# The normalized input kept as two fp16 parts in an attention kernel with a routed gate

### What is the reference?

```python
xn = layernorm(x)
q = xn @ wq                                   # 8 heads of 128
k = (xn @ wk_down) @ wk_up                    # 2 heads, latent of 32
v = (xn @ wv_down) @ wv_up
s = softmax(causal(q @ k.T * 128 ** -0.5)) @ v @ wo
sel = argmax(softmax(gelu(xn[:, -1] @ Wp1 + bp1) @ Wp2 + bp2))
y = gelu(xn @ W1[sel] + b1[sel]) @ W2[sel] + b2[sel]
out = x + s * silu(xn + 0.3 * (y @ Wo + bo))
```

### Which lines change?

The transposed input is read from PSUM by ScalarE twice (an f32 copy to xT, and an fp16 copy into the store) and by VectorE once (the fp16 remainder, into the store). The store takes the place of xnT_all in the same bytes. The weights of values, keys and queries are split into fp16 parts as well, and each f32 product becomes three fp16 products: high by high, high by low, low by high. The values' products of a sequence move behind the transposes of the next one in TensorE's order. The scale of the queries, which the exponential applied, is now split: its root is multiplied into the key weights and the rest stays in A, so that the exponential has no scale; the unit of the maximum's row changes from 16 to 4096.

```diff
 ACT, step1
-                b = s - 3
+                b = s - 2
...
-                    act.wait_ge(xT_ok, b + o + 1)
-                    nc.scalar.copy(xnT_all[:, bass.ds(b + o, 1), :].rearrange("p o t -> p (o t)"), xT[:, b % 2, :]).then_inc(xT_kept, 1)
+                    if b >= 2:
+                        act.wait_ge(h_ps, b + o - 1)
+                    act.wait_ge(xT_ps, b + o + 1)
+                    nc.scalar.copy(xT[:, b % 2, :], bank[(0, 6)[b % 2]][:, 0:T]).then_inc(xT_ok, 1)
+                    nc.scalar.copy(stored(b, o, 0), bank[(0, 6)[b % 2]][:, 0:T]).then_inc(xT_hi_ok, 1)
+                b = s - 3
+                if live(b, looped):
                     act.wait_ge(v_ps, b + o + 1)
 ACT, step2
-                    nc.scalar.activation(probs[:, t, :], bank[4 + t % 2][:, :], ACT.Exp, scale=s_unit[:, 0, t // 3:t // 3 + 1]).then_inc(exp_ok, 1)
+                    nc.scalar.activation(probs[:, t, :], bank[4 + t % 2][:, :], ACT.Exp).then_inc(exp_ok, 1)
 DVE, step1
-                    dve.wait_ge(xT_ps, b + o + 1)
-                    if b >= 2:
-                        dve.wait_ge(h_ps, b + o - 1)
-                        dve.wait_ge(xT_kept, b + o - 1)
-                    nc.vector.tensor_copy(xT[:, b % 2, :], bank[(0, 6)[b % 2]][:, 0:T]).then_inc(xT_ok, 1)
+                    dve.wait_ge(xT_hi_ok, b + o + 1)
+                    nc.vector.tensor_tensor(stored(b, o, 1), bank[(0, 6)[b % 2]][:, 0:T], stored(b, o, 0), ALU.subtract).then_inc(xT_lo_ok, 1)
 DVE, set-up
-            nc.vector.tensor_copy(wvd[:, :], bank[7][:, 256:256 + G * L]).then_inc(wvd_ok, 1)
+            nc.vector.tensor_copy(wvd_parts[:, 0, :], bank[7][:, 256:256 + G * L]).then_inc(wv_step, 1)
+            dve.wait_ge(wv_step, 5)
+            nc.vector.tensor_tensor(wvd_parts[:, 1, :], bank[7][:, 256:256 + G * L], wvd_parts[:, 0, :], ALU.subtract).then_inc(wvd_ok, 1)
...
+                dve.wait_ge(kq_dve, 13)
+                nc.vector.tensor_copy(A_parts[:, 0, :], A[:, :])
+                nc.vector.tensor_copy(wkd_parts[:, 0, :], wkd[:, :]).then_inc(parts_step, 1)
+                dve.wait_ge(parts_step, 1)
+                nc.vector.tensor_tensor(A_parts[:, 1, :], A[:, :], A_parts[:, 0, :], ALU.subtract)
+                nc.vector.tensor_tensor(wkd_parts[:, 1, :], wkd[:, :], wkd_parts[:, 0, :], ALU.subtract).then_inc(parts_step, 1)
 PE, step1
-                    if b >= 2:
-                        pe.wait_ge(v_kept, b + o - 1)
-                    for j in range(TB):
-                        last = mm(bank[(1, 7)[b % 2]][:, G * L * j:G * L * (j + 1)], xT[:, b % 2, 128 * j:128 * j + 128], wvd[:, :],
-                                  start=True, stop=True)
-                    last.then_inc(v_ps, 1)
...
                     if b >= 2:
-                        pe.wait_ge(xT_ok, b + o - 1)
+                        pe.wait_ge(xT_lo_ok, b + o - 1)
...
                     last.then_inc(xT_ps, 1)
+                b = s - 3
+                if live(b, looped):
+                    made = count(pe, b + o + 1, looped)
+                    pe.wait_ge(pool_const, 2)
+                    pe.wait_ge(xT_lo_ok, made)
+                    if b >= 2:
+                        pe.wait_ge(v_kept, b + o - 1)
+                    for j in range(TB):
+                        at = bank[(1, 7)[b % 2]][:, G * L * j:G * L * (j + 1)]
+                        hi, lo = (stored(b, o, i)[:, 128 * j:128 * j + 128] for i in range(2))
+                        mm(at, hi, wvd_parts[:, 0, :], start=True, stop=False)
+                        mm(at, hi, wvd_parts[:, 1, :], start=False, stop=False)
+                        last = mm(at, lo, wvd_parts[:, 0, :], start=False, stop=True)
+                    last.then_inc(v_ps, 1)
 PE, step2
+                def products(at, weights, columns, b):
+                    mm(at, weights[:, 0, columns], stored(b, o, 0), start=True, stop=False)
+                    mm(at, weights[:, 0, columns], stored(b, o, 1), start=False, stop=False)
+                    return mm(at, weights[:, 1, columns], stored(b, o, 0), start=False, stop=True)
...
-                    mm(k_bank(b, looped)[0:G * L, 0:T], wkd[:, :], xnT(b), start=True, stop=True).then_inc(k_ps, 1)
+                    products(k_bank(b, looped)[0:G * L, 0:T], wkd_parts, slice(0, G * L), b).then_inc(k_ps, 1)
...
-                        last = mm(bank[0][:, T * g:T * g + T], A[:, 128 * g:128 * g + 128], xnT(b), start=True, stop=True)
+                        last = products(bank[0][:, T * g:T * g + T], A_parts, slice(128 * g, 128 * g + 128), b)
```

More of the change, by code:

```diff
@@ L38, in layernorm_mla_attention_times_routed_ffn_gate @@
     MASKED = -1e30
-    M_UNIT = 16.0
+    M_UNIT = 4096.0
     TINY = 1e-20
@@ L57, in sem @@
             return ctx.enter_context(nc.semaphore(name))
-        xnT_all = sb("xnT_all", [128, B, T])
+        x_store = sb("x_store", [128, B * T])
+        xnT_parts = x_store[:, :].bitcast(f16).rearrange("p (b i t) -> p b i t", b=B, i=2)
         gate_all = sb("gate_all", [128, B, TB, D])
@@ L64, in layernorm_mla_attention_times_routed_ffn_gate @@
         wkd = sb("wkd", [128, G * L])
-        wvd = sb("wvd", [128, G * L])
+        A_parts = sb("A_parts", [128, 2, H * L], f16)
+        wkd_parts = sb("wkd_parts", [128, 2, G * L], f16)
+        wvd_parts = sb("wvd_parts", [128, 2, G * L], f16)
         U = sb("U", [128, G, D])
@@ L101, in layernorm_mla_attention_times_routed_ffn_gate @@
         b2o_row = flat[0:E, 4224:4224 + D]
-        flat2 = xnT_all[:, :, :].rearrange("p b t -> p (b t)")
+        flat2 = x_store[:, :]
         W2_sb = flat2[:, 0:2048].rearrange("p (e f h) -> p e f h", e=E, f=FB)
@@ L181, in layernorm_mla_attention_times_routed_ffn_gate @@
         eps_add, rstd_ok, xn_ok = sem("eps_add"), sem("rstd_ok"), sem("xn_ok")
-        xT_ps, xT_ok, xT_kept, xb_ok = sem("xT_ps"), sem("xT_ok"), sem("xT_kept"), sem("xb_ok")
+        xT_ps, xT_ok, xT_hi_ok, xT_lo_ok, xb_ok = sem("xT_ps"), sem("xT_ok"), sem("xT_hi_ok"), sem("xT_lo_ok"), sem("xb_ok")
         wsel_ld = [sem(f"wsel_ld{c}") for c in range(CYC)]
@@ L193, in layernorm_mla_attention_times_routed_ffn_gate @@
         s_ps, max_ok, mT_ps, m_row_ok = (sem(n) for n in ("s_ps", "max_ok", "mT_ps", "m_row_ok"))
-        kq_dve, kq_pe = sem("kq_dve"), sem("kq_pe")
+        kq_dve, kq_pe, kq_pool, parts_step = sem("kq_dve"), sem("kq_pe"), sem("kq_pool"), sem("parts_step")
         st_ps, exp_ok, causal_ok = sem("st_ps"), sem("exp_ok"), sem("causal_ok")
@@ L233, in layernorm_mla_attention_times_routed_ffn_gate @@
         LAGS2, FIRST2 = 9, 10
-        KQ_STEPS = 13
         KQ_READ = {4: 1, 6: 4, 8: 8}
@@ L269, in live, with stored @@
             return looped or 0 <= b < B
+        def stored(b, o, i):
+            return xnT_parts[:, bass.ds(b + o, 1), i, :].rearrange("p o t -> p (o t)")
         @block.sync
@@ L445, in step1 @@
                     last.then_inc(xb_ok, 1)
-            run(pool, step1, LAGS1, FIRST1, left=LEFT)
+            for s in range(FIRST1):
+                step1(s, 0, 0, False)
+                if s == 8:
+                    pool.wait_ge(kq_dve, 9)
+                    nc.gpsimd.tensor_tensor(a_unit[:, 1:2], a_unit[:, 0:1], neg_half[0:G, 0:1], ALU.pow).then_inc(kq_pool, 1)
+            run(pool, step1, LAGS1, FIRST1, begun=FIRST1, left=LEFT)
             def step2(s, o, w, looped):
@@ L540, in exponent @@
                         act.wait_ge(gate_ok, B)
-                        act.wait_ge(kq_dve, KQ_STEPS)
                     if b >= 1:
@@ L757, in query_units, with unit_roots @@
                 nc.vector.tensor_scalar(a_unit[:, 0:1], a_unit[:, 0:1], TINY, None, ALU.max).then_inc(kq_dve, 1)
-                dve.wait_ge(kq_dve, 9)
-                nc.vector.reciprocal(a_unit[:, 1:2], a_unit[:, 0:1]).then_inc(kq_dve, 1)
+            def unit_roots():
+                dve.wait_ge(kq_pool, 1)
+                nc.vector.tensor_tensor(a_unit[:, 0:1], a_unit[:, 0:1], a_unit[:, 1:2], ALU.mult).then_inc(kq_dve, 1)
                 dve.wait_ge(kq_dve, 10)
@@ L769, in scaled_queries @@
                 for g in range(G):
-                    last = nc.vector.tensor_scalar(A[:, 128 * g:128 * g + 128], A[:, 128 * g:128 * g + 128], s_unit[:, 1, g:g + 1], None, ALU.mult)
+                    nc.vector.tensor_scalar(A[:, 128 * g:128 * g + 128], A[:, 128 * g:128 * g + 128], s_unit[:, 1, g:g + 1], None, ALU.mult)
+                    last = nc.vector.tensor_scalar(wkd[:, L * g:L * g + L], wkd[:, L * g:L * g + L], s_unit[:, 0, g:g + 1], None, ALU.mult)
                 last.then_inc(kq_dve, 1)
+                dve.wait_ge(kq_dve, 13)
[4 more added lines that the diff above has]
+                nc.vector.tensor_tensor(wkd_parts[:, 1, :], wkd[:, :], wkd_parts[:, 0, :], ALU.subtract).then_inc(parts_step, 1)
             for s in range(3, FIRST1):
@@ L781, in _ @@
                 if s == 9:
+                    unit_roots()
                     scaled_queries()
@@ L979, in _ @@
                 if s % 2:
```

(18 more changed lines are left out.)

### What does the profiler show before the change?

How to read it: one execution, slowest core, us unless ns; L and a number is a source line. 1 busy time by engine, 2 the same in 40 slices (tenths; PEclk the granted TensorE clock), 3 DMA queues, 4 the chain that set the end, 5 groups by cost and what they waited for, 6 DMA issues and landing times.

```text
span 452.7 us, 14840 instructions
## 1 busy us (share of the span) xinstructions
PE 410.8 (91%) x4645; PEld 322.0 (71%) x4676; DVE 346.3 (76%) x853; ACT 333.5 (74%) x686; POOL 284.4 (63%) x363
## 2 busy tenths in 40 slices
PE   3788899999988899999999999999999999978884
PEld 2677788888854567777777777777777777766663
DVE  4064998888766688887888788888888788866773
ACT  2223466666651999889998999899998999887791
POOL 4023466666600668886788778886888778876622
PEclk9996999999996999999999999999999999998889
DMA  4704444444322231343332422424234333343011
GB/s 141 207 12 154 152 152 174 164 171 163 118 68 77 66 96 55 84 109 84 93 94 71 118 86 70 107 71 113 76 78 106 88 90 86 79 101 99 4 48 48
DMA packets 49400, 45.01 MB, mean 99 GB/s; under 512 B 5923, under 2 KB 38484, under 8 KB 49364
## 3 DMA queue, kind: packets, MB, share of 16 engines
q1 hardware_dynamic: 49364, 44.55, 34.3%
HBM read 11.80 MB, written 4.19 MB: 35 GB/s over the span
## 4 chain that ended last, share of the span: by engine, by line
PE 44%; DVE 18%; issue 16%; ACT 8%; DMA 4%; SPq 3%; POOL 3%; DVEq 1%; POOLq 1%; ACTq 0%
DVE neg_max L797 7%; PE bank L1053 6%; PE bank L1080 5%; PE bank L1008 4%; PE bank L1106 3%; PE bank L1105 3%; PE bank L1104 3%; ACT big L545 3%; ACT big L554 3%; PE bank L1084 3%; PE bank L1055 2%; DVE xn L811 2%; PE bank L1019 2%; PE bank L1081 2%; PE bank L876 2%
## 5 line engine op out<-in xcount | busy, mean ns | idle before, releaser
L466 POOL TENSOR_TENSOR big<-big 128x512 f16<-128x512 f32 x120 | 160.6, 1348 | 56.3 <-ACT big L554 53.1
L545 ACT ACTIVATE big<-bank,s_unit 128x512 f32<-128x512 f32 x192 | 130.9, 685 | 25.1 <-PE bank L1081 19.2
L797 DVE TENSOR_REDUCE neg_max<-bank 128x2 f32<-128x512 f32 (+1 forms) x192 | 130.1, 681 | 15.1 <-PE bank L1055 12.2
L554 ACT CAST big<-big 128x512 f16<-128x512 f32 x192 | 116.8, 612 | 6.3 <-POOL big L455 2.9
L1053 PE MATMUL bank<-k_stack,q_stack 96*128 96x128 f16 (+1 forms) x512 | 75.6, 251 | 10.7 <-DVE neg_max L797 5.4
L790 DVE TENSOR_TENSOR big<-big 128x512 f16<-128x512 f32 x72 | 71.0, 994 | 0.3 <-ACT big L554 0.2
L1104 PEld LDWEIGHTS bank<-v_w,big 128*128 128x128 f16 x768 | 61.0, 96 | 11.2 <-issue 2.3
L1104 PE MATMUL bank<-v_w,big 128*128 128x33 f16 x768 | 65.4, 178 | 2.7 <-DVE big L790 2.6
L1106 PE MATMUL bank<-v_w,big 128*128 128x33 f16 x768 | 65.3, 178 | 0.0
L1105 PE MATMUL bank<-v_w,big 128*128 128x32 f16 x768 | 65.3, 178 | 0.0
L455 POOL TENSOR_SCALAR_AFFINE_SELECT big<-big 128x512 f32<-128x512 f32 x64 | 41.7, 651 | 35.5 <-ACT big L545 33.3
(11 more groups left out here) (151 smaller groups left out, 793.6 us busy)
## 6 DMA issues: line engine op xcount, KB each, us to landing
big<-big SPq DMA_DIRECT2D x32, 321.0 KB, 2.5
q_stack<-q_hi SPq DMA_DIRECT2D x64, 128.0 KB, 2.6
x_in<-L_attn_x SPq DMA_DIRECT2D x32, 128.0 KB, 2.2
q_stack<-q_lo SPq DMA_DIRECT2D x64, 64.0 KB, 2.2
x_in<-L_attn_x SPq DMA_DIRECT2D x16, 256.0 KB, 3.1
out<-zth SPq DMA_DIRECT2D x16, 256.0 KB, 3.1
v_w<-v_all SPq DMA_DIRECT2D x16, 132.0 KB, 2.1
k_stack<-k_parts SPq DMA_DIRECT2D x30, 64.0 KB, 2.1
```

The lines of the kernel that those rows point to most:

```text
L466: nc.gpsimd.tensor_tensor(p_lo[:, b % 2, t, :], probs[:, t, :], p_hi[:, b % 2, t, :], ALU.subtract).then_inc(lo_rest, 1)
L545: nc.scalar.activation(probs[:, t, :], bank[4 + t % 2][:, :], ACT.Exp, scale=s_unit[:, 0, t // 3:t // 3 + 1]).then_inc(exp_ok, 1)
L554: nc.scalar.copy(p_hi[:, b % 2, t, :], probs[:, t, :]).then_inc(p_hi_ok, 1)
L797: nc.vector.tensor_reduce(neg_max[:, b % 2, blk, R * g + heads.start:R * g + heads.stop], bank[2 + u % 2][:, :].rearrange("p (h k) -> p h ...
```

### How fast was the old version?

| | |
|---|---|
| Time, median of 3 runs | 449.32 us (447.0 to 451.36) |
| Profiled execution, its own time | 454.49 us |
| Span of the profiled execution | 452.7 us |
| Granted TensorE clock, mean | 0.969 |
| TensorE (PE) busy | 410.8 us, 91% |
| VectorE (DVE) busy | 346.3 us, 76% |
| ScalarE (ACT) busy | 333.5 us, 74% |
| GpSimd (POOL) busy | 284.4 us, 63% |
| Chain that ended last, by engine | PE 44%, DVE 18%, issue 16%, ACT 8% |

### What was predicted before the run?

The prediction took TensorE to fill both long stages. From 449.3 us it subtracted 9 for the attention's products, let the first stage's changes cancel and added 1 for set-up: about 441 us, range 431 to 452 us.

### Did it help?

The kernel now needs 1.8% more time.

The kernel with the change takes 457.51 us (median of 4 runs, 455.77 to 458.5), the one before 449.66 us (4 runs, 447.0 to 451.36): a ratio of 1.0176, with an interval from 1.0114 to 1.0238. It is slower by 7.85 us.

The account below looks back on a forecast made before the run.

Parts of the forecast that it names:

- The price of the products: Attention, queries and keys of one sequence: nine fp16 products of 256 columns take about 1.04 us, replacing f32 products of 0.87 and 0.58 us.
- The step that failed: Attention: TensorE, busy 156.74 of 160 us, fills the stage, so most of its saved time shortens the kernel, 9 us counted.
- 9 us of 13: Attention: shorter query and key products save 13 us of TensorE time over 32 sequences, of which 9 us were counted.
- the forecast 0.41: Attention: microseconds saved per sequence by replacing the f32 products of queries and keys with nine fp16 products.
- the right warning: Attention: the chain also passes through VectorE's maxima and issue gaps, so 9 us were counted instead of 13.
- a discount of 4 us on a gain: Attention: the 13 us saving was counted as 9 us because of VectorE's maxima and issue gaps.
- The rival that was named: First stage: its loop with two ScalarE copies becomes the period, adding 13 us, about 458 us; slower by over 1% had chance 0.16.
- the prediction added 1: Set-up: splitting the weights into fp16 parts costs 1 us more.
- freed time and longer loop cancel: First stage: TensorE time freed by shorter value products offsets the loop lengthened by two ScalarE copies and a subtraction, net zero.

### Why was the prediction wrong?

It forecast 441 us and a gain; the change cost 7.85 us (457.51 against 449.66). The main cause is an order between two engines. In each sequence of the attention, VectorE subtracts a first remainder of the probabilities between two maxima while GpSimd subtracts a pair of others; a remainder is what is left of the probabilities behind their fp16 part. All of them read SBUF, and the two engines take turns: a VectorE remainder cut to one column took 0.15 us when it began ahead of GpSimd's second, and 1.14 us, up to that one's end, when it began 0.03 us behind. Before, in the 24 sequences from the fifth to the 28th, VectorE always fell between GpSimd's two and took 0.68 to 0.84 us. After, in 12 of these 24 GpSimd's second began first, VectorE's took 1.24 to 1.64 us, and the maximum, the next scores and the whole chain moved with it. From the fifth sequence to the last the attention took 254.7 us instead of 248.0: 6.7 of the 7.85 us. With one added wait that lets VectorE go first, and nothing else changed, no turn was late, this stretch took 250.6 us and the kernel 450.2 us; the same wait in the kernel before made that one 0.37% slower.

**The price of the products was right, within 0.07 us.** The prediction took nine fp16 products of a sequence at 1.04 us, against 1.45 us of f32. In the traces they take 1.11 us: 0.45 us for the keys, 0.66 us for the queries.

**The step that failed: that TensorE bounds the attention, and that most of its saving shows in the time.** The prediction read "busy 156.74 of 160 us" as the bound and took 9 us of 13. TensorE had slack behind that busy time. When VectorE's first remainder was cut to one column, steps of 8.6 us appeared with TensorE's instructions as they are after the change; f32 products would add 1.45 - 1.11 = 0.34 us to such a step, so TensorE's own bound in the kernel before is about 8.9 us, an estimate from these traces. That kernel's shortest steady steps, from one sequence's first maximum to the next one's, take 9.08 us, most 9.1 to 9.2, every fourth some 9.45. The best ones after the change take 9.0 to 9.1, so that about a tenth of a microsecond of the forecast 0.41 shows even where no turn is late. What holds those steps passes through VectorE's maxima and its remainder, as the one of one column shows. The prediction had the right warning ("the chain also passes through VectorE's maxima"), but priced it as a discount of 4 us on a gain.

**What it did not ask: what the freed engines would meet.** No term of its sum stood for a change of order among the other engines. Before, in most sequences VectorE's first remainder began some 0.3 us ahead of GpSimd's second; after, where it still went first, 0.04 us or less. The exponential became 90 ns shorter because its scale operand went (687 to 597 ns), a saving that the prediction left out. Giving back the exponential's 90 ns alone left 4 late remainders of 24 and 453.46 us; giving back TensorE's time alone left 7 and 454.89 us; giving back both left none, and 451.45 us. More work made the kernel faster, so it is the position in time that costs, and both savings moved it. Why late and early turns alternate is argued only: a late step hands the next one its data at another time.

**The rival that was named was the wrong one.** A slower kernel was to come from the first stage, whose loop gained a ScalarE copy. That stage stayed at 2.74 and 2.75 us a sequence, and up to the fifth sequence's queries the change cost 0.3 us, set-up included, where the prediction added 1. So "freed time and longer loop cancel" held in its number, but by luck: the chain of waits between 75 and 110 us passes through statistics, normalization and additions of VectorE and GpSimd, and neither TensorE's products nor the ScalarE copies were in it, before or after. There too the prediction read a busy TensorE (39.15 of 40 us) as the bound. Of 26 normalizations there 12 grew from about 340 ns to between 520 and 574 ns, each ending 0.08 us after a GpSimd addition beside it; whether that is the same taking of turns was not tested, and it did not lengthen the stage.

### What carries over to other kernels?

A VectorE subtraction with both inputs in SBUF and a GpSimd subtraction that reads SBUF took turns here, in no order but that of their starts; before making other engines faster, look at the gap by which the critical one gets its turn, here 0.3 us in most sequences before the change and a few hundredths of a microsecond after it. A saving on the busiest engine is worth only the distance to the next loop, and a busy share of 98%, as TensorE had in the attention, does not tell that distance: ask which wait ends last in two steps that follow each other. Where steps alternate between two lengths after a change, compare an instruction's shortest and longest duration first: the wait inside VectorE's remainder, up to 1 us, counted as busy time and stood in no list of waits.

### What did the runs show of the hardware?

A VectorE subtraction of one column lasted 0.15 us, or 1.14 us when GpSimd's subtraction of 512 columns had begun 0.03 us earlier; it then ended when that one did. Leaving out the per-partition scale made an exponential of 128 x 512 about 90 ns shorter. Ten runs of the kernel with the added wait lay between 449.24 and 455.02 us, and in the traces of these kernels the first stage began up to 4 us earlier or later whatever the change; for differences of one or two microseconds the time of one sequence in the steady steps is the better measure.
